# Eight expert passes, the last with 128 + 32 slots, in place of nine of 128

## The diff under test

Slots are handled so that the ninth pass goes away. The busiest expert is found at run time and put last: pass 0 is always expert 0 (the busiest index is moved to 7 when it would be 0), and a table `plan` tells the passes after it which expert and rows to take, so the queue engines load the expert's number from memory. The last pass carries 128 slots as before and 32 more. The high and low parts of the 32 rows lie side by side as one 64-column operand, so each unit has 12 matmuls for the 128 and 8 for the 32. The 32 rows have their own load, transposes, bias matmul, evictions and splits, and in this pass the low parts use three buffers instead of four. Both sets of rows are added by `combine`. The further passes now run if the busiest expert has over 160 tokens or another one over 128. The core of the diff:

```diff
+LAST = NE - 1
+EXTRA = 32
+BOTH = 2 * EXTRA
...
                 elif NE * C // P <= z < NE * C // P + NE:
                     e = z - NE * C // P
-                    sp.dma_start(y_dram[e * C + SLOTS:(e + 1) * C, :].rearrange("(p r) (a n) -> p (r a) n", p=P, a=8),
-                                 zero[:, :].rearrange("p (a n) -> p a n", a=1).to_broadcast([P, (ROUNDS - 1) * 8, 128])).then_inc(zeroed, 16)
+                    sp.dma_start(y_dram[e * C:(e + 1) * C, :].rearrange("(p r) (a n) -> p (r a) n", p=P, a=8),
+                                 zero[:, :].rearrange("p (a n) -> p a n", a=1).to_broadcast([P, ROUNDS * 8, 128])).then_inc(zeroed, 16)
...
-            def expert(g, e, e_next, row):
+            def plan_of(what, i):
+
+                return sp.value_load(plan[0:1, what, bass.ds(i, 1)], min_val=0, max_val=NE * C - SLOTS if what else NE - 1)
+
+            def expert(g, e, after):
 
                 for u in range(PRE, UNITS):
                     unit(g, u, e)
-                    if u == UNITS // 2 and row is not None:
+                    if u == UNITS // 2 and after is not None:
+                        sp.wait_ge(busy_ready, 1)
+                        e_next, row = plan_of(0, after), plan_of(1, after)
                         sp.wait_ge(x_turned, 2 * g + 2)
                         sp.wait_ge(scattered, 16 * 2 * NT)
                         sp.dma_start(x_slot, rows[bass.ds(row, SLOTS), :]).then_inc(x_in, 16)
-                if e_next is not None:
+                if after is not None:
                     for u in range(PRE):
                         unit(g + 1, u, e_next)
...
-            with sp.Fori(0, NE - 1) as g:
-                expert(g, g, g + 1, (g + 1) * C)
+            sp.wait_ge(planned, 4)
+            with sp.Fori(0, LAST) as g:
+                expert(g, plan_of(0, g), g + 1)
+            busiest = sp.value_load(extra[0:1, 0:1], min_val=1, max_val=NE - 1)
+            sp.dma_start(x_slotx, rows[bass.ds(busiest * C + SLOTS, SLOTS), :]).then_inc(x_inx, 16)
             sp.wait_ge(busy_ready, 4)
-            busiest = sp.value_load(extra[0:1, 0:1], min_val=0, max_val=NE - 1)
             more = sp.value_load(over[0:1, 0:1], min_val=0, max_val=1)
-            expert(NE - 1, NE - 1, busiest, busiest * C + SLOTS)
             with sp.If(more > 0):
-                with sp.Fori(0, MORE) as i:
-                    e = sp.value_load(plan[0:1, 0, bass.ds(i, 1)], min_val=0, max_val=NE - 1)
-                    e_next = sp.value_load(plan[0:1, 0, bass.ds(i + 1, 1)], min_val=0, max_val=NE - 1)
-                    row = sp.value_load(plan[0:1, 1, bass.ds(i + 1, 1)], min_val=0, max_val=NE * C - SLOTS)
-                    expert(i + NE, e, e_next, row)
-            expert(more * MORE + NE, busiest, None, None)
+                with sp.Fori(LAST, LAST + MORE) as i:
+                    expert(i, plan_of(0, i), i + 1)
+            expert(more * MORE + LAST, busiest, None)
...
-            def unit(g, u, b, lhs, final):
+            def unit(g, u, b, lhs, final, counted=True):
 
                 pe.wait_ge(lo_done, g * F_PIECES + LAYER_PIECES + TURN + 2 * u + 2)
-                w_hi, w_lo = (m[u % RAW].rearrange("p (j c n) -> p c j n", j=4, c=4) for m in (hi_ring, lo_ring))
+                w_hi, w_lo = (m.rearrange("p (j c n) -> p c j n", j=4, c=4) for m in (hi_ring[u % RAW], lo_ring[u % (RAW if counted else UP)]))
                 for c in range(4):
                     for n, (x_part, w) in enumerate(((0, w_hi), (0, w_lo), (1, w_hi))):
                         last = pe.matmul(bank[b][:, :].rearrange("p (j n) -> p j n", j=4), lhs[:, c, x_part, :], w[:, c, :, :],
                                          start=False, stop=(final and c == 3 and n == 2))
+                if counted:
+                    last.then_inc(used, 2)
+
+            def unit_x(u, lhs, final):
+
+                w_hi, w_lo = (m.rearrange("p (j c n) -> p c j n", j=4, c=4) for m in (hi_ring[u % RAW], lo_ring[u % UP]))
+                for c in range(4):
+                    x_both = lhs[:, c, :, :].rearrange("p a s -> p (a s)")
+                    for n, w in enumerate((w_hi, w_lo)):
+                        last = pe.matmul(bank[7][0:BOTH, :].rearrange("p (j n) -> p j n", j=4), x_both, w[:, c, :, :],
+                                         start=False, stop=(final and c == 3 and n == 1))
                 last.then_inc(used, 2)
 
+            def bias_x(col):
+
+                pe.matmul(bank[7][0:BOTH, :], pick3, b16[:, col:col + 512], start=True, stop=False)
+
+            def turn_hx(b):
+
+                pe.wait_ge(h_copiedx, b + 1)
+                if b:
+                    pe.wait_ge(h_lox, b)
+                for k in range(4):
+                    last = pe.matmul(bank[6][:, k * EXTRA:(k + 1) * EXTRA], h_rowx[:, k * P:(k + 1) * P], stack, start=True, stop=True)
+                last.then_inc(h_turnedx, 1)
+
             def combine(g, i):
 
                 pe.wait_ge(y_copied, 2 * g + i + 3)
+                pe.wait_ge(y_copiedx, i + 1)
                 for t in range(NT):
-                    pe.matmul(bank[(0, 1, 4, 5, 6, 7)[NT * i + t]][:, :], backT[:, t, :], y_row[:, i * 512:(i + 1) * 512],
-                              start=True, stop=True).then_inc(comb_full, 1)
-
-            def expert(g, final):
+                    out_ = bank[(0, 1, 4, 5, 6, 7)[NT * i + t]][:, :]
+                    pe.matmul(out_, backT[:, t, :], y_row[:, i * 512:(i + 1) * 512], start=True, stop=False)
+                    pe.matmul(out_, backTx[:, t, :], y_rowx[i], start=False, stop=True).then_inc(comb_full, 1)
+
...
+            def expert_last(g):
+                pe.wait_ge(x_lo, 2 * g + 2)
+                pe.wait_ge(pick2_ready, 3)
+                pe.wait_ge(x_inx, 16)
+                for k in range(KT):
+                    last = pe.matmul(bank[7][:, k * EXTRA:(k + 1) * EXTRA], x_slotx[:, k * P:(k + 1) * P], ident[:, 0:EXTRA], start=True, stop=True)
+                last.then_inc(x_turnedx, 1)
+                pe.wait_ge(g_ready, 1)
+                for t in range(NT):
+                    pe.transpose(bank[5][0:BOTH, t * P:(t + 1) * P], backx[:, t, :], ident[:, :])
+                for t in range(NT):
+                    last = pe.transpose(bank[6][:, t * P:(t + 1) * P], back[:, t, :], ident[:, :])
+                last.then_inc(g_turned, 1)
+                for b in range(4):
+                    bias_row(b % 2, 512 * b, True)
+                    unit(g, 2 * b, b % 2, xt[:, 0:4], False, False)
+                    if b == 0:
+                        pe.wait_ge(x_lox, 1)
+                        pe.wait_ge(g_copied, 2)
+                    else:
+                        turn_h(g, b - 1)
+                        turn_hx(b - 1)
+                    bias_x(512 * b)
+                    unit_x(2 * b, xtx[:, 0:4], False)
+                    unit(g, 2 * b + 1, b % 2, xt[:, 4:8], True, False)
+                    unit_x(2 * b + 1, xtx[:, 4:8], True)
+                for i in range(2):
+                    pe.wait_ge(y_copied, 2 * g + i + 1)
+                    bias_row(2 + i, DF + 512 * i, True)
+                    for q in range(4):
+                        if i == 0:
+                            pe.wait_ge(h_lo, 4 * g + q + 1)
+                        unit(g, 8 + 4 * i + q, 2 + i, hid[:, 4 * q:4 * q + 4], q == 3, False)
+                        if q == 0:
+                            if i == 0:
+                                turn_h(g, 3)
+                                turn_hx(3)
+                            else:
+                                pe.wait_ge(y_copiedx, 1)
+                            bias_x(DF + 512 * i)
+                        if i == 0:
+                            pe.wait_ge(h_lox, q + 1)
+                        unit_x(8 + 4 * i + q, hidx[:, 4 * q:4 * q + 4], q == 3)
+                        if i == 1 and q == 1:
                             combine(g, 0)
-                if final:
-                    combine(g, 1)
+                combine(g, 1)
...
-            def lo_f(g, u):
+            def lo_f(g, u, ring_=RAW):
 
                 dve.wait_ge(hi_done, g * F_PIECES + LAYER_PIECES + 2 * u + 2)
-                dve.tensor_tensor(lo_ring[u % RAW], raw[:, u % RAW, :], hi_ring[u % RAW].bitcast(F32), ALU.subtract)\
+                if ring_ == UP:
+                    dve.wait_ge(used, g * F_PIECES + LAYER_PIECES + SPLIT + 2 * (u - UP + 1))
+                dve.tensor_tensor(lo_ring[u % ring_], raw[:, u % RAW, :], hi_ring[u % RAW].bitcast(F32), ALU.subtract)\
                    .then_inc(lo_done, 2)
...
+                    if final and u == 0:
+                        dve.wait_ge(x_hix, 1)
+                        dve.tensor_tensor(xtx[:, :, 1, :], bank[7][:, 0:KT * EXTRA].rearrange("p (k c) -> p k c", k=KT),
+                                          xtx[:, :, 0, :].bitcast(F32), ALU.subtract).then_inc(x_lox, 1)
...
             link(dve.tensor_copy(small[:, 62:63], busy_i[:, 0:1]))
```

(148 more changed lines are left out.)

18 lines of the change are left out of this document (14 added, 4 removed).

## What the kernel has to compute

```python
logits = jnp.einsum('bsh,he->bse', x, Wr) + br
probs = jax.nn.softmax(logits, axis=-1)
top_p, top_i = jax.lax.top_k(probs, K)                      # K = 2 of E = 8
cw = jnp.sum(jax.nn.one_hot(top_i, E, dtype=x.dtype) * top_p[..., None], axis=-2)
h = jax.nn.relu(jnp.einsum('bsh,ehd->bsed', x, W1) + b1)    # 1024 -> 2048
y = jnp.einsum('bsed,edh->bseh', h, W2) + b2                # 2048 -> 1024
out = jnp.einsum('bseh,bse->bsh', y, cw)
```

## The kernel as it stood

| | |
|---|---|
| time, median of 3 runs | 1035.47 us (1035.47 to 1037.88) |
| the profiled execution: its own time | 1036.86 us |
| the profiled execution: its span | 1035.1 us |
| TensorE matmul busy | 994.3 us, 96% |
| VectorE busy | 775.6 us, 75% |
| ScalarE busy | 636.0 us, 61% |
| from 700 to 750 us of the span: TensorE busy, DMA share, rate | 50.00 us, 1.02, 370 GB/s |
| from 560 to 620 us: the same | 54.12 us, 0.62, 223 GB/s |

### One profiled run, no edit

How to read it: one execution, slowest core, us unless ns; L and a number is a source line. 1 busy time by engine, 2 the same in 40 slices (tenths; PEclk the granted TensorE clock), 3 DMA queues, 4 the chain that set the end, 5 groups by cost and what they waited for, 6 DMA issues and landing times.

```text
span 1035.1 us, 15030 instructions
## 1 busy us (share of the span) xinstructions
PE 994.3 (96%) x5191; PEld 845.7 (82%) x5227; DVE 775.6 (75%) x1082; ACT 636.0 (61%) x826; POOL 148.5 (14%) x188
## 2 busy tenths in 40 slices
PE   4999999999999999989999899999999999999998
PEld 4898999888889899978888777787888878787775
DVE  7446878867585869767754788888878888788787
ACT  4357787523221233789962667777777777777772
POOL 3003242510001002243320300000000000000013
PEclk9999999999999999989999899999999999999999
DMA  8562332446555763211105399999999999999996
GB/s 314 170 184 82 103 107 78 125 137 178 164 154 166 214 190 123 82 41 41 42 1 209 140 352 356 369 382 387 354 384 365 378 372 368 377 353 382 372 347 228
DMA packets 140505, 237.31 MB, mean 229 GB/s; under 512 B 6908, under 2 KB 48124, under 8 KB 137892
## 3 DMA queue, kind: packets, MB, share of 16 engines
q1 hardware_dynamic: 135780, 225.91, 63.6%
q0 software_dynamic: 1760, 6.37, 1.6%
q10 hardware_dynamic: 2912, 4.34, 1.1%
HBM read 206.56 MB, written 30.03 MB: 229 GB/s over the span
## 4 chain that ended last, share of the span: by engine, by line
PE 80%; DVE 9%; ACT 7%; issue 2%; DMA 2%; POOL 0%; SPq 0%; DVEq 0%; ACTq 0%; POOLq 0%
PE bank L1320 36%; PE bank L969 5%; PE bank L971 5%; PE bank L970 5%; PE bank L983 4%; PE bank L985 4%; PE bank L984 4%; PE bank L1202 2%; DVE wlo L1395 2%; PE bank L1119 2%; ACT dense L744 2%; PE bank L1046 2%; PE bank L1216 2%; ACT dense L742 1%; PE bank L1307 1%
## 5 line engine op out<-in xcount | busy, mean ns | idle before, releaser
L1699 DVE TENSOR_TENSOR wlo<-raw,whi 128x2048 fp32r<-128x2048 f32 x72 | 164.8, 2290 | 28.3 <-ACT whi L870 28.0
L870 ACT ACTIVATE a_all<-raw 128x2048 fp32r<-128x2048 f32 x72 | 138.1, 1918 | 48.5 <-DMA raw<-in_wffn 27.6
L870 ACT ACTIVATE whi<-raw 128x2048 fp32r<-128x2048 f32 x72 | 137.9, 1916 | 43.2 <-DMA raw<-in_wffn 22.9
L1395 DVE TENSOR_TENSOR wlo<-raw,whi 128x1024 fp32r<-128x1024 f32 (+1 forms) x72 | 110.6, 1541 | 49.4 <-ACT whi L659 48.2
L659 ACT ACTIVATE whi<-raw 128x1024 fp32r<-128x1024 f32 (+1 forms) x72 | 89.0, 1242 | 90.5 <-PE bank L971 47.7
L969 PE MATMUL bank<-a_all,whi 128*128 128x384 f32 x320 | 109.5, 342 | 0.2 <-DVE t_all L1471 0.2
L1699 DVE TENSOR_TENSOR t_all<-raw,a_all 128x2048 fp32r<-128x2048 f32 x36 | 82.5, 2293 | 34.3 <-ACT a_all L870 34.1
L971 PE MATMUL bank<-a_all,wlo 128*128 128x384 f32 x320 | 107.2, 335 | 0.0
L970 PE MATMUL bank<-a_all,whi 128*128 128x384 f32 x320 | 107.1, 335 | 0.0
L1320 PE MATMUL bank<-a_all,xg 128*128 128x512 f32 x360 | 105.3, 406 | 1.2 <-DVE t_all L1699 1.2
L1320 PE MATMUL bank<-whi,t_all 128*128 128x512 f32 x288 | 100.3, 410 | 0.0
(11 more groups left out here) (281 smaller groups left out, 2042.1 us busy)
## 6 DMA issues: line engine op xcount, KB each, us to landing
raw<-in_wffn SPq DMA_DIRECT2D x144, 512.0 KB
raw<-in_wffn SPq DMA_DIRECT2D x72, 1024.0 KB
raw<-in_wall SPq DMA_DIRECT2D x28, 1024.0 KB
raw<-in_wall SPq DMA_DIRECT2D x32, 512.0 KB
yrows<-zero SPq DMA_DIRECT2D x24, 512.0 KB, 7.0
y_rows<-zero SPq DMA_DIRECT2D x8, 1024.0 KB, 8.7
dense<-yrows SPq DMA_DIRECT2D x8, 512.0 KB, 8.0
y_rows<-dense ACTq DMA_DIRECT2D x16, 256.0 KB, 5.7
```

The costliest lines, as they stand in the source:

```text
L870: act.activation(hi_ring[u % RAW], raw[:, u % RAW, :], ACT.Copy).then_inc(hi_done, 2)
L1395: dve.tensor_tensor(ring(wlo, k), part(k), ring(whi, k).bitcast(F32), ALU.subtract).then_inc(lo_done, width(k))
L1699: dve.tensor_tensor(lo_ring[u % RAW], raw[:, u % RAW, :], hi_ring[u % RAW].bitcast(F32), ALU.subtract)\
```

## A guess before measuring

TensorE was taken to set the pace, with weight DMA nearly level. The last stretch falls from 104.2 to 93.7 us, 10.5 us less; routing (about 2 us) and end (3.5 us) leave about 5 us gain: 1030 us, range 1021 to 1038 us.

## Timing with the edit

Run time went up by 0.86%.

The changed kernel took 1045.49 us (median of 4 runs, 1044.02 to 1046.36) against 1036.24 us for the kernel before (1035.47 to 1037.88): a ratio of 1.0086, with a 95% interval of 1.007 to 1.0103. It is slower by about 9 us. The profiled execution took 1045.83 us, its span is 1044.1 us. No further pass ran: the trace holds eight.

The account below looks back on a forecast made before the run.

Parts of the forecast that it names:

- TensorE sets the pace of the passes, 48 us each, and the change leaves them alone: Passes before the last: TensorE work of 47.9 us each, close to 48.7 us between input splits; no slowdown priced.
- nearly level: In the passes, weight DMA runs nearly level with TensorE; ScalarE waits often, under 2 us each time.
- TensorE may stand about 4 us before the last pass: Before the last pass: the 32 rows' load is issued behind its first weight units, idling TensorE about 4 us.
- The late rows are the only wait before the last pass: Entry to the last pass: about 4 us of standing for the late 32 rows; no wait for instructions was counted.
- 320 matmuls at 0.228 us, 73.0 us, whatever the width of the operand: Last pass: 20 matmuls per unit, 73.0 us in all, since a narrow operand does not shorten the 512 streamed columns.
- 3.4 us from the split of the input until the previous pass has emptied TensorE: Start of the last stretch, counted from the input split: 3.4 us until the previous pass has emptied TensorE.
- Transposes about 4 us in the last pass: Last pass on TensorE: all transposes together take about 4 us.
- The first combine: Last pass: the first combine takes 5.6 us, twice the 2.84 us of the combine at the end.
- The end 3.5 us longer: After the last unit: one more eviction and a combine twice as long add 3.5 us.
- The routing 2 us longer: Routing on VectorE: a handful of small operations and three half-wide selections add about 2 us.

Follow-up runs that it names:

- the kernel with neither wait: Changed kernel with the 32 rows loaded early and the block of further passes and its branch left out on TensorE: 1033.80 us, ratio 0.9973.
- the straight code: Block of further passes and its branch left out on TensorE: 1037.93 us on the changed kernel, 1033.80 us with the 32 rows also loaded early.

## Review

### Why the prediction was wrong

The prediction put the kernel at 1030 us, 5 us faster; it took 1045.5 us, 9 us slower. **The main cause is how TensorE comes into the last pass: it jumps over the code of the further passes, which never run, and waits for rows that were asked for late.** Without that code on TensorE the changed kernel took 1037.9 us, with an early load of the rows 1042.6 us, with both 1033.8 us. These 11.7 us are the difference between a change that loses 9 us and one that gains 2 to 3 by its ratio to the kernel before. In the traces the two spans differ by 12.2 us: 9.2 at the start of the last pass (5.35 of standing, 3.7 at a low clock), 3.7 in the six passes before it, and 0.7 the other way elsewhere. The kernel before makes the same jump, into its ninth pass. In its trace it stood 1.71 us there and its clock stayed at 1.00; in the one trace of it with eight small operations added on VectorE it stood 1.98 us and the clock fell to 0.59 for 4 us. Without the jump it took 1036.0 instead of 1036.4 us, which is no difference clear of the noise.

- *TensorE sets the pace of the passes, 48 us each, and the change leaves them alone.* The first half held for the kernel before: 48.0 us in five of six passes, 48.6 us in the first. The second failed: the six passes took 291.7 us instead of 288.6, and the chain of waits there went through weight loads, splits and ScalarE: from 640 to 920 us 24% of it is the DMA of weights, where before it ran through TensorE alone. The prediction had called the DMA "nearly level" and then gave that no price.
- *TensorE may stand about 4 us before the last pass.* It stood 5.35 us for the 32 rows. The step that failed is what follows such a pause: the granted clock was 0.51 for the next 7.7 us, so the transposes at the start (22 matmul records) took 4.7 us instead of 2.4 in the kernel with neither wait, and the first unit with its bias 4.5 us instead of 3.1, which is 3.7 us more. The prediction had no term for the clock.
- *The late rows are the only wait before the last pass.* With the rows loaded early TensorE still stood 2.63 us, while a block of instructions came in. The prediction read the diff's operations and not its control flow. That the jump is the cause is shown by the same branch over one transpose: no idle time, clock 1.00, 1033.6 us. The Trainium skill, "Runtime: NRT & Kernel Launch", section "Instruction fetch mechanics", says that a taken branch to code outside the loaded window must fetch it by DMA before execution goes on; by that rule the trace agrees, with 2.63 us and a packet of 0.02 MB on q8, one of two instruction queues. With the straight code q8 moved none from 925 to 945 us, and 31 packets in the whole trace instead of 33.
- *320 matmuls at 0.228 us, 73.0 us, whatever the width of the operand.* This held: eight matmuls of the 64-column operand took 1.84 us, 0.23 us each.
- *3.4 us from the split of the input until the previous pass has emptied TensorE.* That was read at the last split of the kernel before, at 972.9 us; at the split from which the sum counts, at 924.2 us, it was 4.1 us.
- *Transposes about 4 us in the last pass.* Too low. With neither wait in the way, the start took 2.4 us and each of four turns of the hidden rows 1.53 us, 8.5 us in all: the 32 rows are turned by ordinary float32 matmuls, and each appears in the trace as two. The first combine took 6.2 us, close to the 5.6 us put down.
- *The end 3.5 us longer.* 4.1 us. *The routing 2 us longer.* 1.75 us, and nothing beyond: moving the selections behind the loop gave pass 0 its 1.7 us back in the trace, and the kernel before with 1.7 us of added operations there lost 1.6 us.

With both waits away the change gives 1033.8 us. That is 3.8 us above the forecast, although the 4 us that the forecast allowed for standing are gone; the largest part of the rest is the transposes, 4.5 us more than put down.

What stays open is the way from the jumped-over code to the pace of the passes. Five traces of the changed kernel with the long block show 290.4 to 293.1 us for six passes, three without it 288.0 to 288.8 us. What TensorE waited for is seen: ahead of its transposes of the hidden rows it waited for ScalarE's eviction of those rows, from 640 to 920 us 3.9 to 6.9 us with the block and at most 1.2 us without. Why ScalarE came later was not found. It is not SyncE's look-ups (290.4 us without them) and not the routing (292.2 us with it as short as before). It is not the loading of instructions in the passes either: from 640 to 920 us no trace has a packet on an instruction queue. The kernel before has the same block and holds 48.0 us with it, so it is no cost of the block by itself. In this stretch the DMA queues were as full in both cases (share 1.02 to 1.03), but moved 368 to 371 GB/s with the block and 373 to 375 without, which may only restate the slower pace. The look-ups of ScalarE and GpSimd were not taken out. Nor did every run with the block lose the time: with the early load and no look-ups in SyncE's queue three of ten runs took 1036.6 to 1039.0 us, and none of these was traced.

### What to carry to other kernels

When two passes are merged into one longer last pass, price its entry before its matmuls: each load it needs by the moment its queue can issue it, and the jump that leads to its code. Code for a rare case between a loop and what follows it can cost even when it never runs: 7.6 us in the changed kernel, nothing clear of the noise in the kernel before. With a short block it cost nothing here. But the kernels without the long block cannot serve an overflow; another place for that code was not tried. And when a wait is taken away, expect the next one: here the early load alone returned 2.9 us, the straight code alone 7.6 us, both together 11.7 us.

### What the runs showed of the hardware

- A jump over a loop that holds a whole pass made TensorE stand 2.63 us (1.71 us in the kernel before) while instructions were loaded; over one transpose it made no idle time. With the long block an instruction queue moved two packets of 0.02 MB more than without: 33 against 31 in the changed kernel, 31 against 29 in the kernel before.
- After 5.35 us of idle time the granted clock was 0.51 (the level of 1.2 GHz) for 7.7 us. After shorter pauses it was between the two levels on average, part of the stretch at the lower one: after 2.63 us 0.79 over 8 us; after 1.61 us 0.70 over 4.5 us; after 1.98 us in the kernel before with operations added 0.59 over 4.2 us. After the 1.71 us in the kernel before it stayed at 1.00. So the length of the pause alone did not decide.
- Code on TensorE that stands behind the loop and never runs went with slower passes: 48.4 to 48.9 us a pass in five traces of the changed kernel with it, 48.0 to 48.1 us in three without. That is not explained.
